# Latent attentions in sets of two head pairs: scores in 32-row groups, row sums as a product, key and value expansions on ScalarE

### What is the reference?

```python
qp = q @ Wq.T                                   # q: 256 rows of 256 per batch
k, v = jnp.split(latent_kv @ Wkv_expand.T, 2, axis=-1)   # 64 rows
scores = einsum('bhqd,bhkd->bhqk', qh, kh) / sqrt(16)
scores = where(tril(ones((256, 64))), scores, min)
attn = softmax(scores, axis=-1)                 # 16 heads x 256 x 64 per batch
out = einsum('bhqk,bhkd->bhqd', attn, vh)       # back to 256 x 256
return out @ Wout.T
```

### What was edited?

A batch is now worked in two sets, and a set in two units (i = 0, 1). A unit is one of four 32-row groups of the query and key channels (r), that is 2 heads of each half g, for both halves q: 128 x 512 scores in a bank of its own. So there are 4 banks for two sets, and the scores of a head pair are a product over 32 rows, against keys of two heads instead of eight. The product with the values is done on probabilities that aren't divided yet; beside it, a product with 32 columns that hold ones for each head gives the row sums, spread over the channels, and VectorE divides (a reciprocal of 128 x 256 and a multiplication). GpSimd's products and VectorE's sums go. Keys and values are spread by ScalarE with a scale by row or by copies, into values that GpSimd has zeroed. The weights of layer 3's attention are loaded without a wait for x, into a place of their own; x is the first load of the program; the loops are unrolled. Products with values run three sets behind the softmax. The rest of the diff renumbers semaphore counts of layers 1 and 2.

Removed lines stand in the listing above; in their place there is "..." here.

```diff
...
+        lat_w, _ = take(28672, [1536])
         lat_wq = lat_w[:, 0:KT * D].rearrange("p (k c) -> p k c", k=KT)
         lat_wo = lat_w[:, 512:512 + G * D].rearrange("p (k c) -> p k c", k=G)
         lat_wkv = lat_w[0:L, 1024:1536]
...
+        lat_k = at_m[:, 0:B * G * 2 * L].rearrange("p (b g a l) -> p b g a l", b=B, g=G, a=2)
         lat_v = at_f[:, 0:B * D].rearrange("p (b c) -> p b c", b=B)
         lat_qs = at_f[:, B * D:B * D + B * QT * G * P].rearrange("p (b q g c) -> p b q g c", b=B, q=QT, g=G)
...
+        lat_p, lat_pt = (a.rearrange("p q c -> p (q c)").rearrange("p (r c) -> p r c", r=4) for a in (at_p, at_pt))
+        lat_inv = at_o[:, 0, 0:D]
         lat_oT = at_r[:, 0, 0, 0:2, :].rearrange("p q (g c) -> p q g c", g=G)
...
+        SETS = 2 * B
+        LAT_BANK, LAT_T, LAT_Y, LAT_O = (2, 3, 4, 5), 1, 0, (6, 7)
+        def lat_pair(m, i):
+            return 2 * (m % 2) + i
+        def q_banks(t):
+            return (0, 1) if t == 0 else (6, 7)
         def sp_latent(n):
...
             nc.sync.dma_start(lat_w, d[f"lat{n}"]).then_inc(lat.w, 16)
+        def pool_latent(n):
+            nc.gpsimd.memset(lat_v.rearrange("p b c -> p (b c)"), 0.0).then_inc(lat.zero, 1)
+            pool_ln(2 * n)
         def pe_latent(n):
...
+            pe, s, again, T0 = nc.tensor, lat, n // 3, turns_before[n]
             pe.wait_ge(load.ctx, 32)
             pe.wait_ge(s.w, 16 * again + 16)
             for g in range(G):
...
+                ins = pe.matmul(PS[:, 3, g * B * L:(g + 1) * B * L], lat_wkv[:, g * P:(g + 1) * P], ctx_t[0:L, :],
                                 start=True, stop=True)
             ins.then_inc(s.kv_ps, 1)
             for b in range(B):
...
+                ins = pe.matmul(PS[:, 1 + b // 2, (b % 2) * D:(b % 2 + 1) * D],
                                 ctx_d[:, b, :, :].rearrange("p a l -> p (a l)"), lat_wkv[:, D:2 * D],
                                 start=True, stop=True)
             ins.then_inc(s.kv_ps, 1)
+            x_ready(pe, 2 * n)
             pe.wait_ge(load.const, 48)
+            pe.wait_ge(s.kv, 2 * again + 2)
             pe_transpose_tiles(xn, ln.xn, 2 * n * NT, ln.xT_ps)
...
+            def projected(t, g):
+                for k in range(KT):
+                    ins = pe.matmul(PS[:, q_banks(t)[g], :], lat_wq[:, k, g * P:(g + 1) * P],
+                                    xT[:, k, t * NT // 2:(t + 1) * NT // 2, :].rearrange("p t c -> p (t c)"),
+                                    start=(k == 0), stop=(k == KT - 1))
+                ins.then_inc(s.q_ps, 1)
+            def scores(m):
+                b = m // 2
+                pe.wait_ge(s.q_sb, 4 * again + (2 if b < 2 else 4))
+                if m >= 2:
+                    pe.wait_ge(soft.sub, T0 + 2 * m - 2)
+                for q in range(QT):
+                    for g in range(G):
+                        for i in range(2):
+                            r = lat_pair(m, i)
+                            rows = slice(32 * r, 32 * r + 32)
+                            pe.matmul(PS[:, LAT_BANK[r], (2 * q + g) * P:(2 * q + g + 1) * P], lat_qs[rows, b, q, g, :],
+                                      lat_k[rows, b, g, :, :].rearrange("p a l -> p (a l)"), start=(q == 0 and g == 0), stop=False)
+                for i in range(2):
+                    ins = pe.matmul(PS[:, LAT_BANK[lat_pair(m, i)], 0:2 * P], ident_b[:], mask_lat[:, 0:2 * P], start=False, stop=True)
                 ins.then_inc(s.s, 1)
...
+            def transposed(m, i):
+                pe.wait_ge(soft.p, T0 + 2 * m + i + 1)
+                if m or i:
+                    pe.wait_ge(soft.t, T0 + 2 * m + i)
+                for j in range(4):
+                    ins = pe.transpose(PS[:, LAT_T, j * P:(j + 1) * P], lat_p[:, lat_pair(m, i), j * P:(j + 1) * P], ident[:])
                 ins.then_inc(soft.t_ps, 1)
...
+            def values(b, q):
+                pe.wait_ge(soft.t, T0 + 4 * b + 4)
+                if b:
+                    pe.wait_ge(s.ot, NT * again + 2 * (b - 1) + q + 1)
+                for a in range(2):
+                    for g in range(G):
+                        for r in range(4):
+                            j = 4 * g + r
+                            weights = own_half[:, 0:2 * HD] if a else lat_v[:, b, j * 2 * HD:(j + 1) * 2 * HD]
+                            ins = pe.matmul(PS[32 * r:32 * r + 32, LAT_O[q], a * D + g * P:a * D + (g + 1) * P], weights,
+                                            lat_pt[:, r, (2 * q + g) * P:(2 * q + g + 1) * P], start=True, stop=True)
                 ins.then_inc(s.o_ps, 1)
             def output(b, q):
                 pe.wait_ge(s.ot, NT * again + 2 * b + q + 1)
...
+                if n or b or q:
+                    pe.wait_ge(soft.x, NT * n + 2 * b + q)
                 for g in range(G):
...
+                    ins = pe.matmul(PS[:, LAT_Y, 0:D], lat_oT[:, q, g, :], lat_wo[:, g, :], start=(g == 0), stop=(g == G - 1))
                 ins.then_inc(soft.y_ps, 1)
...
+            pe.wait_ge(ln.xT, ln_xT_before[2 * n] + 2)
+            projected(0, 0)
+            projected(0, 1)
+            pe.wait_ge(ln.xT, ln_xT_before[2 * n] + 4)
+            projected(1, 0)
+            pe.wait_ge(kvs.rot, 1)
+            scores(0)
+            projected(1, 1)
+            for m in range(1, SETS + 3):
+                if m % 2 and m >= 3:
+                    for q in range(QT):
+                        values((m - 3) // 2, q)
+                if m % 2 == 0 and m >= 4:
+                    output((m - 4) // 2, 0)
+                if m <= SETS:
+                    transposed(m - 1, 0)
+                if m < SETS:
+                    scores(m)
+                if m <= SETS:
+                    transposed(m - 1, 1)
+                if m % 2 == 0 and m >= 4:
+                    output((m - 4) // 2, 1)
         def act_latent(n):
...
+            act, s, again, T0 = nc.scalar, lat, n // 3, turns_before[n]
+            act.wait_ge(load.const, 48)
+            act.wait_ge(s.kv_ps, 2 * again + 1)
+            for g in range(G):
+                for a in range(2):
+                    ins = act.activation(lat_k[:, :, g, a, :], PS[:, 3, g * B * L:(g + 1) * B * L].rearrange("p (b l) -> p b l", b=B),
+                                         ACT.Copy, scale=parity[:, a:a + 1])
+            ins.then_inc(s.kv, 1)
+            act.wait_ge(s.kv_ps, 2 * again + 2)
+            act.wait_ge(s.zero, again + 1)
+            for a in range(2):
+                rows = slice(L * a, L * (a + 1))
+                for two in range(2):
+                    to, ps = (v.rearrange("p (b j e c) -> p b j e c", b=2, j=PAIRS, e=2)[:, :, :, a, :] for v in
+                              (lat_v[rows, 2 * two:2 * two + 2, :].rearrange("p b c -> p (b c)"), PS[rows, 1 + two, :]))
+                    ins = act.activation(to, ps, ACT.Copy)
+            ins.then_inc(s.kv, 1)
             act_ln(2 * n)
             for t in range(2):
                 for g in range(G):
                     act.wait_ge(s.q_ps, 4 * again + 2 * t + g + 1)
                     act.activation(lat_qs[:, t * B // 2:(t + 1) * B // 2, :, g, :],
...
+                                   PS[:, q_banks(t)[g], :].rearrange("p (b q c) -> p b q c", b=B // 2, q=QT),
+                                   ACT.Copy, scale=HD ** -0.5).then_inc(s.q_sb, 1)
+            def exponential(m, i):
+                p = lat_p[:, lat_pair(m, i), :]
+                act.wait_ge(soft.sub, T0 + 2 * m + i + 1)
+                act.activation(p, p, ACT.Exp).then_inc(soft.p, 1)
+            def evacuated(m, i):
+                act.wait_ge(soft.t_ps, T0 + 2 * m + i + 1)
+                if m >= 2:
+                    act.wait_ge(s.o_ps, NT * again + 2 * (m // 2))
+                act.activation(lat_pt[:, lat_pair(m, i), :], PS[:, LAT_T, :], ACT.Copy).then_inc(soft.t, 1)
+            for m in range(SETS + 1):
+                for i in range(2):
+                    if m:
+                        evacuated(m - 1, i)
+                for i in range(2):
+                    if m < SETS:
+                        exponential(m, i)
+                if m < 2:
+                    act_up_hi(n, m)
...
         def dve_latent(n):
...
+            dve, s, again, me, T0 = nc.vector, lat, n // 3, own["dve"], turns_before[n]
             x_ready(dve, 2 * n)
...
             dve_ln(2 * n)
...
             if n == 0:
                 dve_masks()
...
+            def softened(m, i):
+                r = lat_pair(m, i)
+                scores = PS[:, LAT_BANK[r], :].rearrange("p (h l) -> p h l", l=L)
+                highest = small[:, r % 2, 0, 8 * (r // 2):8 * (r // 2) + 8]
+                dve.wait_ge(s.s, SETS * again + m + 1)
+                me.link(dve, dve.tensor_reduce(highest, scores, AX.X, ALU.max))
+                if m >= 2:
+                    dve.wait_ge(soft.t_ps, T0 + 2 * m + i - 3)
```

(121 more changed lines are left out.)

39 lines of the change are left out of this document (8 added, 31 removed).

### What did one profiled run look like?

The page is one execution under the profiler, slowest core; times in us unless marked ns, Lnnn a source line. Parts: engine busy times, 40 slices in busy tenths (PEclk is TensorE's granted clock), DMA queues, the critical chain, the costliest instruction groups (busy, mean ns, idle before and its releaser), DMA issues.

```text
span 1449.1 us, 20725 instructions
## 1 busy us (share of the span) xinstructions
PE 1253.0 (86%) x7884; PEld 818.8 (56%) x7884; DVE 921.5 (64%) x1725; ACT 509.4 (35%) x1135; POOL 361.0 (25%) x330
## 2 busy tenths in 40 slices
PE   4666959999969999999899669978999566799998
PEld 2345546799854566566657435655555334456655
DVE  3657666667747666666667585875666555576666
ACT  1332323111123333343343225633343133355553
POOL 0220030365511333333103220000333122033332
PEclk9887979999979999999899787998999788899999
DMA  3001125000033444444220000000443100044442
GB/s 129 1 19 58 28 77 176 1 1 1 2 140 84 128 118 112 128 112 114 99 108 1 15 1 1 2 1 31 125 128 115 46 15 0 10 124 124 127 121 74
DMA packets 41503, 97.59 MB, mean 67 GB/s; under 512 B 5414, under 2 KB 18214, under 8 KB 39360
## 3 DMA queue, kind: packets, MB, share of 16 engines
q1 hardware_dynamic: 41408, 96.31, 22.1%
HBM read 94.88 MB, written 1.42 MB: 66 GB/s over the span
## 4 chain that ended last, share of the span: by engine, by line
PE 69%; issue 12%; DVE 11%; ACT 3%; POOL 3%; DMA 1%; SPq 0%; POOLq 0%; DVEq 0%; ACTq 0%
PE PS L1321 9%; PE PS L1322 9%; PE PS L1323 9%; PE PS L1342 4%; PE PS L1344 4%; PE PS L1343 4%; PE PS L948 3%; PE PS L966 2%; PE PS L1130 2%; PE PS L1933 2%; POOL arena L320 2%; PE PS L1950 2%; PE PS L935 1%; PE PS L937 1%; PE PS L936 1%
## 5 line engine op out<-in xcount | busy, mean ns | idle before, releaser
L1515 POOL TENSOR_TENSOR arena<-arena,m_g 128x512 f32<-128x512 f32 x144 | 184.9, 1285 | 443.3 <-DMA m_g<-gate_rows 251.6
L1321 PE MATMUL PS<-arena 128*128 128x512 f16 x640 | 246.2, 385 | 5.2 <-DVE arena L1452 2.2
L1322 PE MATMUL PS<-arena 128*128 128x512 f16 x640 | 245.9, 384 | 0.0
L1323 PE MATMUL PS<-arena 128*128 128x512 f16 x640 | 245.5, 384 | 0.0
L1342 PE MATMUL PS<-arena 128*128 128x256 f16 x640 | 174.5, 273 | 12.0 <-DVE arena L1472 10.3
L1344 PE MATMUL PS<-arena 128*128 128x256 f16 x640 | 174.4, 273 | 0.0
L1343 PE MATMUL PS<-arena 128*128 128x256 f16 x640 | 174.4, 273 | 0.0
L1455 DVE SCALAR_TENSOR_TENSOR arena<-arena,PS 128x512 f32<-128x512 f32 x116 | 79.7, 687 | 134.8 <-ACT arena L1412 134.6
L1412 ACT ACTIVATE arena<-PS 128x512 f32<-128x512 f32 x116 | 69.2, 597 | 264.1 <-PE PS L1323 264.1
L1472 DVE TENSOR_TENSOR arena<-arena 128x512 f16<-128x512 f32 x144 | 114.9, 798 | 2.6 <-ACT arena L1422 2.6
L1323 PEld LDWEIGHTS PS<-arena 128*128 128x128 f16 x640 | 63.3, 99 | 77.9 <-issue 4.1
(11 more groups left out here) (268 smaller groups left out, 2310.3 us busy)
## 6 DMA issues: line engine op xcount, KB each, us to landing
w_stage<-in_up SPq DMA_DIRECT2D x80, 256.0 KB, 2.9
m_g<-gate_rows SPq DMA_DIRECT2D x70, 256.0 KB, 4.3
arena<-in_heads SPq DMA_DIRECT2D x16, 1088.0 KB, 5.0
w_stage<-in_down SPq DMA_DIRECT2D x80, 128.0 KB, 4.1
m_g<-gate_rows SPq DMA_DIRECT2D x19, 512.0 KB, 3.9
m_g<-gate_rows SPq DMA_DIRECT2D x6, 448.0 KB, 4.2
m_g<-gate_rows SPq DMA_DIRECT2D x6, 384.0 KB, 4.0
m_g<-gate_rows SPq DMA_DIRECT2D x6, 320.0 KB, 3.9
```

The lines of the kernel that those rows point to most:

```text
L1321: pe.matmul(to, w_hi, x_hi, start=(k == 0), stop=False)
L1322: pe.matmul(to, w_lo, x_hi, start=False, stop=False)
L1323: ins = pe.matmul(to, w_hi, x_lo, start=False, stop=(k == KT - 1))
L1515: pool.tensor_tensor(m_c[:, st % 2, :], m_b[:, st % LAG, :], m_g[:, st // 2 % 2, st % 2, :], ALU.mult).then_inc(s.c, 1)
```

### How long did it take before?

| what | us |
|---|---|
| time, median of 3 (1444.55 to 1448.44) | 1444.75 |
| the profiled execution: its own time, its span | 1450.99, 1449.1 |
| busy: PE, VectorE, ScalarE, GpSimd | 1253.0, 921.5, 509.4, 361.0 |
| weights of layer 0's attention landed | 9.68 |
| first and last maximum over scores begin (L468; layer 0 first, layer 3 last) | 39.0, 1219.0 |
| first and last product with the reciprocals begin (L320) | 45.3, 1224.2 |
| busy from 60 to 75 us: PE, VectorE, ScalarE, GpSimd | 10.80, 7.63, 5.58, 3.01 |
| granted clock of the span, and from 60 to 105 us | 0.925, 0.77 |
| last feed-forward matmul of layer 2 begins; load of layer 3's attention weights is issued | 1130.95, 1135.24 |

### What was predicted before the run?

The prediction took a chain through all engines to bound the latent attention. With 8 to 9 us per loop and 10 to 13 us ahead of it, 20 us per stage, twice, 40 us, it forecast 1405 us, 8 times in 10 between 1384 and 1422.

### What happened to the run time?

The kernel now needs 3.0% less time.

The changed kernel takes 1404.28 us, the median of 4 runs (1402.86 to 1407.21); the kernel before took 1446.6 us beside it (4 runs). The ratio is 0.9697, with a 95% interval of 0.965 to 0.9745. The profiled execution took 1403.32 us, its span is 1400.4 us.

What follows compares the result with a forecast made beforehand.

Steps and rivals of the forecast that it cites:

- bound by a chain and not by an engine: Latent attention: a chain through all engines bounds it; GpSimd's products start 16.84 us apart from batch to batch.
- 20 us per stage, 40 us in all: Both latent attention stages: the gains ahead of the loop and in it together save 20 us per stage, twice.
- 10 to 13 us per head: Ahead of each stage's loop: expansions leave VectorE's path, loads and products move ahead, first scores wait less; 10 to 13 us saved.
- 8 to 9 us per loop: Loop over a stage's batches: about 10 us saved, less the longer drain, so 8 to 9 us.
- The batches were put at 13.5 us each: Loop of the latent attention: with hops, 13.5 us per batch instead of 16.8.
- longer drain: End of each stage's loop: a longer drain cuts the gain of about 10 us to 8 to 9 us.
- PE's 13 us per batch: PE in the loop: about 13 us per batch, since the scores become 32 short matmuls per set-pair.
- VectorE's 11.5 us per batch: VectorE in the loop: about 5.5 us maxima and subtractions, 3.5 reciprocals, 2.6 the rest; 11.5 us per batch.
- a reciprocal estimated at 1.75 us: VectorE's division: a reciprocal of 128 x 256 at 1.75 us, estimated from 203 ns for 8 and 253 ns for 16 elements.
- That in layer 0 the layer norm was waiting for weights and would no longer: Ahead of layer 0's loop: the layer norm no longer waits for weights that land at 9.68 us.
- The way to a slower kernel: Short score matmuls and doubled value products don't overlap, fill PE to 20 us per batch: 1455 us; chance of slower 0.03.

### Why was the prediction right?

The main cause of the 42.3 us is that work went off the way that every set and every stage has to wait for, in two places. In the loop over the batches, row sums, reciprocals and GpSimd's products no longer stand ahead of the transposes: with them put back the kernel took 1421.88 us instead of 1404.28. In the head, which is the part ahead of the first maximum over scores, ScalarE spreads keys and values instead of VectorE, and in layer 3 the load and the products behind it no longer wait for x: with the spreading on VectorE again and the loads late, it took 1420.7 us, and with the loads alone late 1408.95 us. With both places put back it took 1438.53 us; with the keys eight heads wide and the first scores behind all four query projections besides, 1446.27 us, against 1447.64 us of the kernel before beside it.

In shares: 4.7 us the earlier loads and products, 11.7 us the spreading off VectorE, 17.8 us the sums and GpSimd off the chain (1438.53 - 1420.7), 7.7 us the narrower keys and the first scores' shorter wait (1446.27 - 1438.53). The kernel before had medians of 1446.6, 1447.06 and 1447.64 us in its three groups of runs, so a share is good to a us or two. The 17.8 us aren't waiting alone: with the sums put back the granted clock of layer 0's loop was also lower (0.71 against 0.85), and no run separates the two.

- **That the attention is bound by a chain and not by an engine: right.** Before, PE's transposes waited 12.7 us of the 67 us of layer 0's loop for GpSimd's product, and no engine was busy for more than 43.5 of them. With the sums put back in the changed kernel, PE stood 19.6 us of 70 waiting for GpSimd; in the changed kernel GpSimd has no part in the loop. There VectorE is now busy for 45.5 of 58 us, so it is no longer far from being the limit.
- **20 us per stage, 40 us in all: right**, 19.5 us in layer 0 and 21.1 us in layer 3 by the traces. The forecast of 1405 us is 0.7 us off the measured 1404.28. That it is so near is luck in part, as the next two points show: in layer 3 the head gained 3 us more than the top of its range and the loop 3 us less than the bottom of its own.
- **10 to 13 us per head: right in layer 0 (11.1 us), too small in layer 3 (16.0 us).** The prediction gave as reasons that the load, the products and the spreading go ahead of x and that the first scores wait for less projection. Undoing the load and the products alone makes layer 3's head 7.3 us longer (14.4 to 21.7), and spreading on VectorE another 3.2 us (to 24.9). Wide keys and the wait for all projections bring it to 29.8 us, from 24.7 us with both places put back: 1.6 us of this by a later start of normalised x, the keys' part, and 3.5 us from there to the first maximum, the projections'. The last step was named without a price.
- **8 to 9 us per loop: right in layer 0 (8.4 us), too large in layer 3 (5.1 us).** In layer 0 two misses nearly cancel. The batches were put at 13.5 us each; by the reciprocals they are 12.1 to 13.2 us apart. From the first addition to x of the first batch to that of the last the loop took 35.3 us instead of 46.2, 10.9 us less where 10 was forecast; but it took 20.7 us instead of 17.8 to reach the first addition, 3 us that the prediction didn't have. Its longer drain of 1 to 2 us didn't come: the end of the loop was 0.5 us shorter. In layer 3 the batches are 12.3 to 14.2 us apart, the same steps gained 8.1 us, and the way to the first addition grew by 3.6 us. The same 482 matmul instructions kept PE busy for 46.0 us there, at a granted clock of 0.81, and for 42.6 us in layer 0, at 0.85.
- **PE's 13 us per batch: too large.** It was busy for 42.6 us of layer 0's loop and 46.0 us of layer 3's, 10.7 and 11.5 us per batch, and it stood 10.4 us of layer 0's loop waiting for exponentials.
- **VectorE's 11.5 us per batch: right**, from a reciprocal estimated at 1.75 us that took 1.756 us; the six groups of VectorE in layer 0's loop are 46.1 us for four batches. The Trainium skill, VectorE: DVE Perf Modes, section First, the fixed hardware budget, says that the reciprocal is an iterative divide with a repeat count of 8. The traces agree that an element of it costs several times one of a plain pass: (1756 - 253) / 240 = 6.3 ns per element, against 1.04 ns from a subtraction of 691 ns over 512 columns and a product of 425 ns over 256. That is a factor of 6, and the measured one counts.
- **That in layer 0 the layer norm was waiting for weights and would no longer: right, and worth less than it reads.** The normalised x begins 11 us sooner (23.00 to 11.95 us), but in the changed kernel's program the transposes come behind the spreading of keys and values, and so behind weights that land at 9.35 us: they start at 16.54 us. Loading x first gave nothing: with the old order of loads the first maximum came 1.1 us sooner (26.76 against 27.86 us).
- **The way to a slower kernel, that the short score products over 32 rows don't overlap: it didn't come.** They do: 16 take 1.16 us over 32 rows and 1.95 us over 128, and the kernel with scores over 128 rows took 1408.78 us, so even without this overlap the change would have been faster. That kernel computes sums over four head pairs, so only its time counts.

The chain of waits of the changed kernel, 0 to 90 us, shows what bounds it now (start, us, what):

```profile
2.45 6.90 DMA arena<-in_lat
...
9.48 2.04 PE PS L319 x4
11.52 3.43 PE PS L323 x8
...
16.54 3.64 PE PS L271 x16
20.18 6.16 PE PS L334 x12
...
41.49 1.77 DVE arena L491
...
43.28 0.43 DVE arena L494
...
58.59 0.69 DVE small L481
...
59.30 0.70 DVE arena L484
...
60.03 0.64 ACT arena L437
...
60.71 0.66 PE PS L360 x4
61.37 1.09 PE PS L349 x16
62.46 0.34 PE PS L352 x2
```

The head of layer 0 is for the most part the landing of the weights and PE's own work. In the loop, sets without a division go round through maximum, subtraction, exponential, transposes and scores, 58.59 to 62.80 us; sets with two divisions wait for VectorE, 2 x (1.77 + 0.43) us.

### What carries over to other kernels?

In a stage where no engine is busy throughout, count the steps between one unit's result and the next one's start, and what stands in an engine's program ahead of its first useful work; busy time says little there. A row sum can leave the softmax's chain as a product with ones beside the values, if the division behind it runs beside the next units. Smaller units, 32-row scores and a deeper order, taken together, did nothing here without it (1446.27 against 1447.64 us): first take the step out, then look at the size.

### What did the runs show of the hardware?

Score products over 32 rows, in alternating row groups, overlap more than products over 128 rows. 16 instructions of 128 columns took 1.16 us over 32 rows against 1.95 us over 128, where the mask product behind them took 0.39 and 0.38 us, so at the same clock. Their weight loads took 0.97 and 1.86 us. No run had 32-row products all in one row group, so the share of the alternation isn't shown by itself. The Trainium skill, TensorEngine Tiling (Array Packing), section Tiling Modes, says that tiles of the array operate independently and can load weights and multiply in parallel; the trace agrees, with a factor of 1.7 for two row groups in turn.

The same 16 instructions over 128 rows took 1.95 us in one set and 3.54 us in the next one. The granted clock of layer 0's loop, 28 to 86 us, was 0.85 in the changed kernel, where PE was busy 42.53 us, 0.88 with scores over all 128 rows (44.16 us), 0.71 with the sums put back (38.58 us), and 0.79 with loads late and spreading on VectorE (46.36 us). It lies between the two levels of 1.2 and 2.4 GHz, as a mean over stretches at either. With the sums put back a part of the longer loop is therefore this clock: 16 score products over 32 rows take 2.01 us in four of seven sets of its chain of waits and 1.09 us in two, where three of five in the changed kernel's take 1.09 us. What sets the clock isn't settled by PE's busy time alone, as the two kernels with PE busy for longer lie on either side of the changed one. The runs don't separate the clock's share from the chain's.

A part of the difference between the two profiled executions doesn't belong to the change. Their spans differ by 48.7 us, the two latent attentions by 40.6. From the end of layer 1's feed-forward stage (first addition to x) to layer 2's first maximum the kernel before took 749.2 - 697.9 = 51.3 us, and the changed kernel 725.0 - 678.6 = 46.4 us; so did all six kernels with a part put back (46.4 or 46.5 us). The rows of windows, first of the kernel before, then of the changed one (window, length, busy us of PE, its loads, VectorE, ScalarE and GpSimd, then granted clock):

```profile
700.00:749.00 49.00, 47.79 (x398) 32.10 (x398) 25.12 (x68) 23.66 (x48) 1.64 (x1) 0.86 0.38 139
```

```profile
681.00:725.00 44.00, 43.18 (x400) 29.04 (x400) 24.68 (x66) 23.38 (x48) 1.64 (x1) 0.96 0.43 155
```

The same work ran at a granted clock of 0.86 and 0.96. That execution of before took 1450.99 us, above its median; why the clock fell for longer in it is open.
